# One tile's gate product made in the ball layer's edge stage and kept in HBM

## The diff under test

For every pair the ball stage now loads the first tile's 64 attribute rows in fp32 (32 KB), multiplies them by the gate's weight in one fp32 matmul, whose output lies in PSUM columns that the one-hots' transposes left free, copies it to SBUF on ScalarE and stores it to a table in HBM (128 KB). The gate stage loads that table's row of the pair on the queue of SyncE, makes the FP32R gate products of the second tile alone (two matmuls instead of four), and adds the gathered rows in two VectorE instructions instead of one: the second tile from PSUM, the first from the loaded table. In the ball stage VectorE's scratch tile `junk` has one buffer instead of two.

```diff
--- before.py
+++ after.py
@@ -1048,8 +1048,10 @@
         x_high = tmp("l2_x_high", [P, W, AW + 1], FP32R)
         x_low = tmp("l2_x_low", [P, W, AW + 1], FP32R)
         hotT = tmp("l2_hotT", [P, 4, G, P], FP32R)
+        attr = tmp("l2_attr", [DE3, R, P])
+        gmade = tmp("l2_gmade", [P, R, G, P])
         scaled = tmp("l2_scaled", [P, 2, G, AW])
-        junk = tmp("l2_junk", [P, 2, G, D])
+        junk = tmp("l2_junk", [P, G, D])
         idx = tmp("l2_idx", [P, RB, G], I32)
         dot, dst2, gap, q, den, rden, prod2, root, rroot, sn, z, la, lb, g, kb, fsrc, fdst = (
             tmp("l2_" + n, [P, NH, HB, G]) for n in ("dot", "dst2", "gap", "q", "den", "rden", "prod2", "root", "rroot", "sn", "z",
@@ -1093,7 +1095,33 @@
             for u, i, j in pairs(eng, BALL_PAIRS, RB):
                 yield u, i, j, i * NH + j // HB, j % HB
 
+        gattr_in = [sem(f"l2_gattr_in{j}") for j in range(R)]
+        gstored = [sem(f"l2_gstored{j}") for j in range(R)]
+        gmult, gmade_in = sem("l2_gmult"), sem("l2_gmade_in")
         with nc.Block() as block:
+            @block.sync
+            def _(sp):
+                def store(u, j):
+                    sp.wait_ge(gmade_in, u + 1)
+                    sp.dma_start(k.g_table[bass.DynSlice(u, 1), :, :].rearrange("u p f -> p (u f)"),
+                                 gmade[:, j, :, :].rearrange("p g e -> p (g e)")).then_inc(gstored[j], 16)
+
+                def load(u, j):
+                    wait(sp, gmult, u + 1 - R)
+                    t = sp.value_load(k.tile_row[0:1, bass.DynSlice(u * G, 1)], min_val=0, max_val=T - G)
+                    sp.dma_start(attr[:, j, :], k.ea3[bass.DynSlice(t, 1), :, :].rearrange("g p e -> p (g e)")).then_inc(gattr_in[j], 16)
+
+                for u, i, j in pairs(sp, BALL_PAIRS, R):
+                    load(u, j)
+                    if reached(u, R - 1):
+                        store(u - R + 1, (j + 1) % R)
+                load(BALL_PAIRS, 0)
+                load(BALL_PAIRS + 1, 1)
+                for u in range(BALL_PAIRS - R + 1, BALL_PAIRS + 2):
+                    store(u, u % R)
+                for j in range(R):
+                    sp.wait_ge(gstored[j], 16 * (BALL_PAIRS // R + (1 if j < 2 else 0)))
+
             @block.gpsimd
             def _(pool):
                 for u, i, j, h, _ in ticks(pool):
@@ -1134,14 +1162,21 @@
                     nc.scalar.activation(la[:, b, :, :], z[:, b, :, :], ACT.Ln, bias=1.0, scale=1.0)
                     nc.scalar.activation(lb[:, b, :, :], z[:, b, :, :], ACT.Ln, bias=1.0, scale=-1.0).then_inc(logs_in, 1)
 
+                def copy_gate(u, i, j):
+                    wait(act, gstored[j % R], i * (RB // R) * 16 + (j // R) * 16)
+                    nc.scalar.activation(gmade[:, j % R, :, :], turn[j % 2][:, :, P:D], ACT.Copy).then_inc(gmade_in, 1)
+
                 for u in range(AHEAD):
                     indices(u, u)
                 copy_hot(0, 0)
+                copy_gate(0, 0, 0)
                 copy_hot(1, 1)
+                copy_gate(1, 0, 1)
                 for u, i, j, h, p in ticks(act):
                     if reached(u, LAG):
                         scale_rows(u - LAG, h + (p - LAG) // HB, (j - LAG) % RB)
                     copy_hot(u + 2, (j + 2) % RB)
+                    copy_gate(u + 2, i + (j + 2) // RB, (j + 2) % RB)
                     indices(u + AHEAD, (j + AHEAD) % RB)
                     if p == 2 and reached(u, HB):
                         roots(h - 1, (j // HB - 1) % NH)
@@ -1163,8 +1198,8 @@
                     if e == 0:
                         dve.wait_ge(gathered[j], i * 16 * G + 16 * G)
                         dve.wait_ge(expanded, u + 1)
-                        wait(dve, product_in, u * G - G)
-                    V.tensor_tensor_reduce(out=junk[:, j % 2, e, :], in0=rows[:, j, e, 0:D], in1=base[j % 2][:, e, 0:D], scale=1.0, scalar=0.0,
+                        wait(dve, product_in, u * G)
+                    V.tensor_tensor_reduce(out=junk[:, e, :], in0=rows[:, j, e, 0:D], in1=base[j % 2][:, e, 0:D], scale=1.0, scalar=0.0,
                                            op0=ALU.mult, op1=ALU.add, accum_out=dot[:, j // HB, j % HB, e:e + 1]).then_inc(product_in, 1)
 
                 def take_dst2(j):
@@ -1272,9 +1307,12 @@
                 mm = nc.tensor.matmul
                 here = Windows(k, pe, 0)
 
-                def turn_hot(u, j):
+                def turn_hot(u, i, j):
+                    pe.wait_ge(gattr_in[j % R], i * (RB // R) * 16 + (j // R) * 16 + 16)
+                    wait(pe, gmade_in, u - 1)
+                    wait(pe, hotT_in, u - 1)
+                    mm(turn[j % 2][:, :, P:D], attr[:, j % R, :], k.we3[0:DE3, D:2 * D], start=True, stop=True).then_inc(gmult, 1)
                     pe.wait_ge(hot_ready, u + 1)
-                    wait(pe, hotT_in, u - 1)
                     for e in range(G):
                         last = nc.tensor.transpose(turn[j % 2][:, e, 0:P], hot[:, j, e, :], k.ident[:, :])
                     last.then_inc(turned, 1)
@@ -1295,10 +1333,10 @@
                         last = mm(seg[j % 2][:, 0:AW], hot[:, j, e, :], scaled[:, j % 2, e, :], start=(e == 0), stop=(e == G - 1))
                     last.then_inc(summed, 1)
 
-                turn_hot(0, 0)
-                turn_hot(1, 1)
+                turn_hot(0, 0, 0)
+                turn_hot(1, 0, 1)
                 for u, i, j, h, p in ticks(pe):
-                    turn_hot(u + 2, (j + 2) % RB)
+                    turn_hot(u + 2, i + (j + 2) // RB, (j + 2) % RB)
                     expand(u, j, here(u, j))
                     if reached(u, LAG):
                         segment(u - LAG, (j - LAG) % RB)
@@ -1561,6 +1599,7 @@
         rows = tmp("l3_rows", [P, R, G, 2 * D])
         attr = tmp("l3_attr", [P, R, G, P])
         stack = tmp("l3_stack", [P, 2, G, P], FP32R)
+        gattr = tmp("l3_gattr", [P, R, D])
         hot = tmp("l3_hot", [P, R, G, P], FP32R)
         hidT = tmp("l3_hidT", [P, 2, DC, G, P])
         gsum = tmp("l3_gsum", [P, 2, G, D])
@@ -1588,6 +1627,7 @@
         seg = [ctx.enter_context(nc.psum_tensor(f"l3_seg{j}", [P, 512], FP32)) for j in range(2)]
         gathered = [sem(f"l3_gathered{j}") for j in range(R)]
         attr_in = [sem(f"l3_attr_in{j}") for j in range(R)]
+        gattr_in = [sem(f"l3_gattr_in{j}") for j in range(R)]
         (idx_set, issued, stack_high, stacked, hot_ready, hid_made, gate_made, hid_in, gsum_in, gate_in, core_made, msg_ready, high_in,
          low_in, summed, added) = (sem("l3_" + n) for n in (
              "idx_set", "issued", "stack_high", "stacked", "hot_ready", "hid_made", "gate_made", "hid_in", "gsum_in", "gate_in",
@@ -1604,6 +1644,8 @@
 
                 for u, i, j in pairs(sp):
                     load(u, j)
+                    wait(sp, gsum_in, u + 1 - R)
+                    sp.dma_start(gattr[:, j, :], k.g_table[bass.DynSlice(u, 1), :, :].rearrange("u p f -> p (u f)")).then_inc(gattr_in[j], 16)
                 load(PAIRS, 0)
 
             @block.gpsimd
@@ -1680,7 +1722,9 @@
                     one_hots(nc, k, u, j, hot, hot_ready)
                     dve.wait_ge(gate_made, u + 1)
                     wait(dve, gate_in, u - 1)
-                    V.tensor_tensor(gsum[:, b, :, :], p_gate[b][:, :, :], rows[:, j, :, D:2 * D], ALU.add).then_inc(gsum_in, 1)
+                    V.tensor_tensor(gsum[:, b, 1, :], p_gate[b][:, 1, :], rows[:, j, 1, D:2 * D], ALU.add)
+                    dve.wait_ge(gattr_in[j], i * 16 + 16)
+                    V.tensor_tensor(gsum[:, b, 0, :], gattr[:, j, :], rows[:, j, 0, D:2 * D], ALU.add).then_inc(gsum_in, 1)
                     if reached(u, 1):
                         message(u - 1, 1 - b)
                     if reached(u, 3):
@@ -1712,9 +1756,8 @@
                 def gates(u, j):
                     b = j % 2
                     wait(pe, gsum_in, u - 1)
-                    for e in range(G):
-                        for part in (w_high, w_low):
-                            last = mm(p_gate[b][:, e, :], stack[:, b, e, :], part[:, D:2 * D], start=(part is w_high), stop=(part is w_low))
+                    for part in (w_high, w_low):
+                        last = mm(p_gate[b][:, 1, :], stack[:, b, 1, :], part[:, D:2 * D], start=(part is w_high), stop=(part is w_low))
                     last.then_inc(gate_made, 1)
 
                 def times_w2(u, b):
@@ -1832,6 +1875,7 @@
             nc.all_engine_barrier()
             live.clear()
         k.e_table = nc.dram_tensor("e_table", (PAIRS, P, D), FP32).ap()
+        k.g_table = nc.dram_tensor("g_table", (BALL_PAIRS + 2, P, D), FP32).ap()
         k.h = nc.dram_tensor("h_table", (W * P, D), FP32).ap()
         k.x2_table = nc.dram_tensor("x2_table", (W * P, AW), FP32).ap()
         k.p_table = nc.dram_tensor("p_table", (W * P, 2 * D), FP32).ap()
```

## The program it belongs to

```python
def _L3_gnn_ref(x, edge_index, edge_attr, W1, b1, W2, b2, Wg, bg, gamma, beta):
    src, dst = (edge_index[0], edge_index[1])
    ei = jnp.concatenate([x[src], edge_attr], axis=-1)      # 256 + 64 columns
    core = jnp.maximum(ei @ W1 + b1, 0.0) @ W2 + b2
    gate = jax.nn.sigmoid(ei @ Wg + bg)
    msg = gate * core
    agg = jax.ops.segment_sum(msg, dst, num_segments=x.shape[0])
    out = agg + x
    ...
```

## Baseline

| | |
|---|---|
| Time, median of 3 (lowest to highest) | 4591.09 us (4587.60 to 4593.02) |
| Profiled execution, its own time; its span | 4592.09 us; 4590.3 us |
| Busy: PE, VectorE (DVE), ScalarE (ACT), GpSimd (POOL) | 84%, 67%, 35%, 59% |
| Ball stage, 2450 to 2600 us: busy of 150 us | PE 111.28, DVE 112.25, ACT 84.31, POOL 113.72 |
| its granted clock, DMA share, GB/s | 0.93, 0.40, 106 |
| Gate stage, 3500 to 4000 us: busy of 500 us | PE 500.00, DVE 407.76, ACT 276.85, POOL 247.50 |
| its granted clock, DMA share, GB/s | 1.00, 0.61, 172 |
| One fp32 PE record of 128x256 (`l_p_core<-w,l_hidT`, L1726) | 379 ns mean |
| One PSUM copy of 128x256 on ACT in the ball stage (`l_hotT`, L1116) | 384 ns mean |

### One profiled run, no edit

One profiled execution on the slowest core, in us unless ns is written; L12 is line 12 of the kernel. 1 busy time (PEld: TensorE's weight loads), 2 busy tenths in 40 slices (PEclk: granted clock), 3 DMA queues, 4 the chain that ended last, 5 costly groups with the idle time before them and its releaser, 6 DMA issues. The chain is left out here.

```text
span 4590.3 us, 99719 instructions
## 1 busy us (share of the span) xinstructions
PE 3851.5 (84%) x19982; PEld 3233.1 (70%) x19983; DVE 3076.5 (67%) x10002; ACT 1584.7 (35%) x4816; POOL 2686.4 (59%) x2791
## 2 busy tenths in 40 slices
PE   5999999889999999565777777753899999999993
PEld 4777777667777777454566666631799999999992
DVE  4444444446655655776777777765688888888887
ACT  0000000020000000443455555563455555555551
POOL 5777777637777777333777777710444444444441
PEclk7999999999999999787899999986999999999996
DMA  6888888637777777001434443300566666666662
GB/s 200 237 235 234 236 235 236 183 97 232 232 229 231 233 229 232 16 0 42 107 106 106 106 107 106 106 18 32 160 171 171 172 171 172 171 171 171 172 171 61
DMA packets 457139, 722.55 MB, mean 157 GB/s; under 512 B 76309, under 2 KB 347549, under 8 KB 456997
## 3 DMA queue, kind: packets, MB, share of 16 engines
q0 software_dynamic: 149696, 437.90, 35.5%
q1 hardware_dynamic: 259493, 239.79, 17.2%
q10 hardware_dynamic: 47808, 43.54, 2.7%
HBM read 664.35 MB, written 56.57 MB: 157 GB/s over the span
## 5 line engine op out<-in xcount | busy, mean ns | idle before, releaser
L357 POOL DMA_INDIRECT l_rows<-p_table,l_idx x664 | 630.3, 949 | 650.4 <-ACT l_idx L348 546.1
L348 ACT ACTIVATE l_idx<-src_t 128x2 int32 (+1 forms) x1341 | 264.3, 198 | 1527.9 <-DVE l_msg L798 774.8
L357 POOL DMA_INDIRECT l_rows<-x_table,l_idx x672 | 637.5, 949 | 249.2 <-issue 175.2
L357 POOL DMA_INDIRECT l_rows<-h_table,l_idx x664 | 645.3, 972 | 216.6 <-issue 171.3
L357 POOL DMA_INDIRECT l_rows<-in_x,l_idx x664 | 630.3, 949 | 219.5 <-issue 187.7
L364 DVE TENSOR_SCALAR l_hot<-iota,rel_t 128x128 f32<-128x128 f32 (+1 forms) x2672 | 675.6, 302 | 58.0 <-issue 50.7
L372 DVE TENSOR_TENSOR agg<-agg,l_seg 128x257 f32 (+1 forms) x1332 | 554.1, 416 | 181.8 <-issue 133.6
L1726 PE MATMUL l_p_core<-w,l_hidT 128*128 128x256 f32 x2656 | 627.0, 379 | 0.0
L1295 PE MATMUL l_seg<-l_scaled,l_hot 128*128 128x257 f32 x1344 | 390.7, 416 | 203.9 <-DVE agg L372 154.4
L1726 PEld LDWEIGHTS l_p_core<-w,l_hidT 128*128 128x128 f32 x2656 | 503.5, 190 | 66.5
L459 PE MATMUL l_prod<-we,l_attr 128*128 128x256 f32 x1992 | 485.8, 380 | 4.9 <-DMA l_attr<-in_ea 4.9
(11 more groups left out here) (325 smaller groups left out, 7861.3 us busy)
## 6 DMA issues: line engine op xcount, KB each, us to landing
l_attr<-in_ea SPq DMA_DIRECT2D x664, 192.0 KB
l_attr<-in_ea SPq DMA_DIRECT2D x666, 64.0 KB
e_table<-l_made ACTq DMA_DIRECT2D x332, 128.0 KB
l_made<-e_table SPq DMA_DIRECT2D x332, 128.0 KB
l_rows<-x_table,l_idx POOLq DMA_INDIRECT x672, 2.8
l_rows<-in_x,l_idx POOLq DMA_INDIRECT x664
l_rows<-h_table,l_idx POOLq DMA_INDIRECT x664
l_rows<-p_table,l_idx POOLq DMA_INDIRECT x664
```

The costliest lines, as they stand in the source:

```text
L348: nc.scalar.activation(idx[:, j, :], table_cols(k.src_t, u), ACT.Copy).then_inc(idx_set, 1)
L357: nc.gpsimd.indirect_dma_start(rows[:, j, e, :], None, table, bass.IndirectOffsetOnAxis(idx[:, j, e:e + 1], 0)).then_inc(gathered[j], 16)
```

## Measured

The kernel now needs 2.3% more time.

| | before | after |
|---|---|---|
| Time, median | 4591.08 us | 4698.15 us (4690.69 to 4704.49) |
| Ratio to before, 95% interval | | 1.0233 (1.0216 to 1.0251) |
| Busy: PE, DVE, ACT, POOL | 84%, 67%, 35%, 59% | 87%, 66%, 36%, 57% |
| Ball stage: first gather to last scaled row | 870.8 us | 967.6 us |
| Gate stage: first to last gate sum | 1266.0 us | 1281.1 us |

What follows compares the result with a forecast made beforehand. The prediction took GpSimd to pace the ball stage and a VectorE-ScalarE loop as long as PE's work to hold the gate stage. Sum: 4591 + 30 (gate loop) + 3 (ball stage) = 4624 us, range 4600 to 4655.

Steps and rivals of the forecast that it cites:

- the new fp32 product fits into the time in which PE is free: Ball stage: one fp32 product of 256 columns fits into PE's free 0.65 us per pair, since GpSimd paces the stage.
- start and last store: Ball stage: the new product's only cost, put at 3 us in all.
- the mean 0.65 us per pair: Ball stage: PE's free time per pair, with PE busy 111 of 150 us.
- two records of 0.38 us: Ball stage: PE's cost of the new product per pair, each record at most 0.38 us by the profile page.
- The copy on ScalarE: Ball stage: a 0.38 us PSUM copy per pair, claimed to fit without slowing the stage.
- a loop of VectorE and ScalarE: Gate stage: sum to sum takes 3.79 us and no link waits for PE, so removed matmuls gain nothing.
- the sum in two instructions: Gate stage: one 0.68 us sum becomes two of about 0.41 us, adding 0.09 us per pair, 30 us over 332.
- the sum of the links, 0.06 us: Gate stage: two sums less their overlap and the old sum, 0.82 - 0.08 - 0.68 = 0.06 us per pair.
- the 0.03 us allowed for one more wait: Gate stage: allowance per pair on top of 0.06 us, making 0.09 us.
- the strongest rival: Gate stage: loop has hidden slack, stage follows PE down 76 us, kernel about 4518 us; chance of faster 0.12.

## Looking back

### Why the prediction was wrong in size

The direction was right; the time was not. 4624 us was predicted, with a range up to 4655 us, and 4698 us was measured.

**The main cause was put at nothing.** The prediction said that the new fp32 product fits into the time in which PE is free in the ball stage, and put 3 us on that stage, for its start and last store; it took 97 us more (870.8 to 967.6 us). The product contracts over 64 rows among matmuls of 128 rows, and at either border PE starts the load of the weights only when the matmul before has all but ended: 0.33 us of gap twice per pair in the weight loads. With the gaps a pair takes PE 2.34 us packed instead of 1.56 us: 0.44 us are the product's columns (2.00 - 1.56, from the run on 128 rows) and 0.34 us the gaps (2.34 - 2.00). With the product made on 128 rows, half of them zeros, the ball stage took 869.0 us and the kernel 4604.9 us, so 93 of the 107 us belong to the 64-row form, and the product as such cost the ball stage nothing that shows. The Trainium skill (TensorEngine Tiling (Array Packing), Key Properties) says that a change of the tiling mode drains TensorE. If a 64-row matmul among 128-row ones is such a change, the trace agrees, with 0.33 us at either border and 0.65 us at half clock.

**Free time was read as a mean.** PE was busy 111 of 150 us, and the prediction spent the mean 0.65 us per pair. Its own figures did not fit there: two records of 0.38 us are 0.76 us, and 0.38 us was the mean of another matmul's records at the full clock, not an upper bound (the new product's took 376 to 792 ns, median 480). More to the point, the stage has a stop of 3.6 to 6.1 us once in 24 pairs, the granted clock is half (1.2 GHz) behind it, and the time that PE is free is what makes up for both. GpSimd needs 2.50 us per pair (841 us of gathers / 336); at 2.34 us PE gains only 0.16 us on it per pair, or 3.4 us in the 21 pairs at the full clock. Against that stand the stop, and three pairs of up to 4.34 us. For one pass: 21 x 2.34 + 3 x 4.34 + 4.3 = 66.5 us without shorter waits; from stop to stop the trace shows 68.35 us in this pass (65.3 to 70.3 in all), where GpSimd's pace is 60 us. With the product on 128 rows the same sum is 22 x 2.00 + 3.81 + 2.62 + 4.26 = 54.7 us, under 60: there the stop is made up.

**The clock was left out.** Before the change PE was back at the full clock 3.2 to 6.1 us after a stop; with the 64-row product it took 5.6 to 15.5 us, and 11.5 us or more at nine of 12 stops. A pass of 24 pairs took 65.3 to 66.0 us where the clock came back early and 67.8 to 70.3 us where it came back late. That the 64-row product with its gaps keeps the clock low, and not PE's amount of work, is shown by the product on 128 rows made twice: PE has more to do per pair (2.43 us), but the full clock was back after 3.0 to 6.2 us, and the stage was 26 us shorter than with the change. What ends the low clock isn't settled beyond this.

**The rest of the ball stage was read rightly.** The copy on ScalarE and the load and store in HBM cost nothing: with all of them and no product the stage took 869.8 us, at a DMA share of 0.63. The 3 us for start and last store did not show either.

**In the gate stage the mechanism was right and its size half.** The prediction said that the removed matmuls gain nothing, since a loop of VectorE and ScalarE has the same length as PE's work, and that the sum in two instructions lengthens this loop by 0.09 us, or 30 us in all. The stage went from 1266.0 to 1281.1 us, 15 us. The term was mis-sized in two places. In three of four pairs the loop went from 3.79 to 3.86 us, 0.07 us: the sum of the links, 0.06 us, was right, and the 0.03 us allowed for one more wait was not needed. In each fourth pair, where the program's loop of four returns, the pace before was not the loop's 3.79 us but 3.95 us, and there the removed matmuls gave something back: 3.93 us with the change, and 3.86 us with the matmuls alone taken away and the sum in one instruction. That run's gate stage took 1258.8 us and its kernel 4583.0 us, 8 us less than before; the strongest rival, that the stage follows PE down by 76 us, is ruled out.

### What to carry to other kernels

A matmul that contracts over fewer than 128 rows, put between matmuls of 128 rows, is to be priced with a gap on both borders, here 0.34 us net per product; where the rows are there, filling up with zeros to 128 rows takes the gap away (a stage of 869.0 us instead of 967.6). Room on an engine is not its mean idle time: find the periodic stop, and ask whether what is left between two stops makes up for the stop and for the slow clock behind it. And before work is taken off a busy engine, look for a loop of others that is as long: here PE's records left no gap, and taking away half of a product's matmuls was worth 8 us, where their columns counted 76.

### What was not expected of the hardware

- The gap at the borders of the 64-row matmul: 0.33 us each at the full clock, 0.65 us at half. The 64-row product's own load took as long as a 128-row one (186 ns median against 190 for those of the sums).
- After stops of 3.5 to 6.1 us the full clock was back within 2.9 to 6.2 us with 128-row matmuls alone (before, and in both runs with the product on 128 rows), and after 5.6 to 15.5 us with the 64-row product among them.
- Each pass of the 24-pair loop has a stop. In one of the kernel before, VectorE's first instruction of the pass waited 4.30 us for nothing that the profile shows, and PE 5.71 us for VectorE's addition to `agg` behind it, while GpSimd went on. The Trainium skill (Runtime: NRT & Kernel Launch, Instruction fetch mechanics) says that a taken branch can stall for the fetch of its target. The place fits, but no run here moved or removed the stop.
